# Convolution stage of a gated two-layer block: inputs loaded and layer norm statistics taken in four chunks, filter rows reversed by ScalarE and through DRAM

## The chip, the cores and the metric

The kernel runs on one core of one Trainium2 chip. The metric is device time in microseconds (us) of that core, the median of three executions; lower is better. PE is TensorE, DVE is VectorE, ACT is ScalarE, POOL is GpSimd, SP is SyncE, which here only issues DMAs. All arithmetic that matters here is fp32.

## The reference, cut to what matters

The block does, for x of 16 batches x 128 positions x 256 features, four gated residual steps. The first is the one that the change touches: a layer norm of x, and then a long convolution (written with FFTs in the reference) of products of pairs of channels.

```python
x = x + tanh(g_xattn[0]) * L0_xattn(layernorm(x), k, bias, ctx, ctx, 8)   # touched
x = x + tanh(g_ffn[0])   * L0_ffn(layernorm(x), ...)        # 32 experts, top 4
x = x + tanh(g_xattn[1]) * L1_xattn(layernorm(x), ctx, mask)
x = x + tanh(g_ffn[1])   * L1_ffn(layernorm(x), ...)        # 32 experts, top 8

def L0_xattn(v, k, bias, x1, x2, num_heads):                # 16 heads, 8 channels in each
    kv = vr[:, :, :, None, :] * x2r[:, :, None, :, :]       # 8 x 8 products a head
    y = irfft(rfft(kv, n=2 * L) * rfft(k, n=2 * L))[..., :L]   # causal, L = 256
    y = y + kv * skip
    return einsum('bhijl,bhil->bhjl', y, x1r)
```

The causal convolution of length 256 is a product with a Toeplitz matrix made of the 256 numbers of a head's filter row.

## The kernel before, in words

One core holds x in SBUF as `X`, 128 partitions x 16 tiles x 256. A tile t is a head h of the convolution: 8 channels x 16 batches on the partitions. The convolution stage walks over the 16 heads. For each head h:

- ACT normalises the tile into `xn` with `rstd` and `shift` (`v_rows`, L530). PE transposes it (L656), and ACT copies the transpose from PSUM to `vT` (`v_copy`, L518).
- DVE and POOL multiply `vT` with the context `cols`, DVE the low half (`kv_low`, L997), POOL the high half (`kv_high`, L401).
- ACT copies the head's Toeplitz block out of `toep_all` into one of two buffers `toep` (`filter_copy`, L523). The copy counts up the semaphore `A["tp"]`, and PE's `conv(h)` waits for it: six matmuls of 128 x 512 (shown as twelve records, L682) into banks 0 to 3.
- DVE multiplies the four banks with `cols` (`times_x1`, L1019) and adds halves (L1030), POOL adds the rest (`folds`, L417, L424). PE gathers over i (L692) and adds the skip part (L696); DVE gates the sum into `mixed` (`mix_out`, L1007, L1010), and POOL adds it to `X` (`add_mixed`, L410). DVE's `skip_rows` (L990) makes the skip part of the next head, and from head 4 on DVE takes the statistics that the next layer norm wants, one finished tile a head (L1043).

Each engine has its own function `stage_a(h, p)`, which issues its part for head h. On PE that is: transposes of head h+2, `conv(h+1)`, gather of head h. On ACT: `filter_copy(h)`, `v_copy(h+1)`, `v_rows(h+2)`. On DVE: `kv_low(h+1)`, `times_x1(h)` with `mix_out(h-1)` in its middle, `skip_rows(h+1)`, statistics of tile h-4. Each engine takes its instructions strictly in that written order; between engines only semaphores order the work. There is no scheduler: the code's order is the program's order. The middle heads are in hardware loops (`Fori`), the first and the last are written out.

Ahead of the stage stands a prologue. SP issues whole-tensor loads: `X` (2 MB), the Toeplitz windows of the filters (`toep_all`, 2 MB, with rows read in rising order, so that its partitions stand the wrong way round), small parameters, `cols` (2 MB), context rows `rows` (2 MB, in `big`), more parameters, the first half of the experts' weights (6 MB). PE turns `toep_all` round with eight matmuls with the anti-identity `flip` (L664), and ACT copies each result back (L508). DVE takes the statistics of all 16 tiles (L936, L954, L956); ACT takes the root (`std_of`, L503); DVE makes `rstd` with one Newton step and `shift` (L960 to L967). Between the variance and the reciprocal DVE runs `constants()`, which waits for all seven loads of `s_par2` (L940 to L946).

The last quarter of the first experts' weights shares its SBUF with `toep_all` and is loaded only when the last `filter_copy` is done.

## Time and profile before

| What | us |
|---|---|
| device time, three executions | 896.09, 899.08, 898.93 |
| median | 898.93 |
| span of the profiled execution (first to last instruction) | 888.4 |
| median less that span | 10.5 |
| busy: PE, PE weight loads, DVE, ACT, POOL | 644.9, 468.0, 522.5, 195.4, 507.9 |
| convolution stage, from the first `conv` matmul to the last addition to X | 34.19 to 152.5 |

The profiled execution's own device time is not recorded apart from the three; what lies around its span is taken as the 10.5 us to the median. The page's slices are 22.2 us wide. In the first, DMA is busy all the time and PE for three tenths; in slices three to six PE, DVE and POOL are all at 8 or 9 tenths:

```profile
PE   3599996857997898889875177664587778858740
DVE  3689997384767666666742753456665454454322
POOL 1489995003588888888875010000268888888860
PEclk9799999576999989998997586755788787797765
DMA  9960002501244444343444923350134434443347
```

### The profile page before, as it was taken

The numbers are of one execution on the slowest core, as the hardware profiler recorded it, in microseconds if no ns is written. First come the engines' busy times: TensorE is split into PE (matmuls) and PEld (weight loads), VectorE is DVE, ScalarE is ACT, GpSimd is POOL, SyncE is SP. The second block draws the span as 40 slices with busy tenths as digits, with TensorE's granted clock in tenths as the row PEclk, the third lists the DMA queues.
The fourth block names the chain that finished last, engine by engine and source line by source line (L and its number), as shares of the span: only waits on it lengthen the run. The fifth ranks groups of instructions, "written<-read, shape, count | busy, mean of one in ns | idle before, by whom it ended". The sixth has DMA issues, their size and how long they took to land.

```text
span 888.4 us, 12957 instructions
## 1 busy us (share of the span) xinstructions
PE 644.9 (73%) x2750; PEld 468.0 (53%) x2751; DVE 522.5 (59%) x1562; ACT 195.4 (22%) x564; POOL 507.9 (57%) x404
## 2 busy tenths in 40 slices
PE   3599996857997898889875177664587778858740
PEld 1255553834665565656654155663476657646630
DVE  3689997384767666666742753456665454454322
ACT  2211110112332323223221021101142222222210
POOL 1489995003588888888875010000268888888860
PEclk9799999576999989998997586755788787797765
DMA  9960002501244444343444923350134434443347
GB/s 349 402 250 0 0 18 124 190 13 37 56 73 64 69 65 63 57 68 61 76 68 53 391 103 114 147 189 0 26 77 62 66 67 67 72 64 59 60 46 285
DMA packets 50715, 89.97 MB, mean 101 GB/s; under 512 B 15521, under 2 KB 42748, under 8 KB 49026
## 3 DMA queue, kind: packets, MB, share of 16 engines
q0 software_dynamic: 28416, 32.34, 22.4%
q1 hardware_dynamic: 22274, 57.34, 16.9%
q8 instruction: 11, 0.18, 0.1%
q14 instruction: 14, 0.11, 0.0%
HBM read 63.96 MB, written 34.60 MB: 111 GB/s over the span
## 4 chain that ended last, share of the span: by engine, by line
PE 32%; DMA 22%; issue 16%; DVE 14%; POOL 11%; SPq 2%; POOLq 1%; ACT 1%; DVEq 1%; ACTq 0%
DMA acc<-X,idx_y 14%; PE bank L682 10%; POOL X L458 6%; POOL acc L468 6%; PE bank L819 5%; DMA X<-table,idx_x 5%; PE bank L740 3%; DVE big L972 2%; PE bank L834 2%; PE bank L801 2%; DMA down_b<-in_down_bias 2%; DMA scratch<-acc 2%; PE bank L692 2%; PE bank L887 1%; PE bank L905 1%
## 5 line engine op out<-in xcount | busy, mean ns | idle before, releaser
L468 POOL DMA_INDIRECT acc<-X,idx_y x148 | 236.9, 1601 | 54.6 <-issue 36.4
L458 POOL DMA_INDIRECT X<-table,idx_x x148 | 155.7, 1052 | 85.3 <-DVE idx_x L1214 40.0
L819 PE MATMUL bank<-wts,X 128*128 x592 | 173.1, 436 | 0.3 <-issue 0.3
L819 PEld LDWEIGHTS bank<-wts,X 128*128 128x128 f32 x592 | 123.2, 232 | 17.6 <-issue 3.1
L801 PE MATMUL bank<-ident,X 128*128 128x128 f32 x296 | 56.3, 320 | 54.2 <-DMA X<-table,idx_x 54.1
L682 PE MATMUL bank<-scratch,toep 128*128 128x512 f32 x192 | 89.3, 611 | 1.5 <-ACT toep L523 1.4
L792 PE MATMUL bank<-big,toep 16*128 x296 | 57.1, 316 | 40.1 <-issue 29.5
L834 PE MATMUL bank<-wts,mixed 128*128 (+1 forms) x296 | 85.4, 416 | 0.0
L480 POOL MEMSET X<- 128x1152 f32 x2 | 2.1, 1058 | 137.1 <-DMA table<-fold 137.1
L792 PEld LDWEIGHTS bank<-big,toep 16*128 16x128 f32 x296 | 41.9, 200 | 67.9 <-issue 67.9
L1253 DVE TENSOR_SCALAR X<-bank,X 128x256 f32<-128x256 f32 x148 | 64.8, 479 | 17.0 <-PE bank L834 14.6
L1249 DVE TENSOR_SCALAR idx_y<-X 128x2 int32 (+1 forms) x74 | 17.4, 235 | 95.3 <-DMA acc<-X,idx_y 73.7
L801 PEld LDWEIGHTS bank<-ident,X 128*128 128x128 f32 x296 | 35.9, 158 | 68.6 <-DMA X<-table,idx_x 65.9
L1197 DVE TENSOR_SCALAR toep<-iota_f,base,starts 16x128 f32<-16x128 f32 x148 | 48.3, 374 | 36.2 <-issue 36.1
L834 PEld LDWEIGHTS bank<-wts,mixed 128*128 128x128 f32 (+1 forms) x296 | 57.7, 217 | 6.4 <-issue 0.4
L585 ACT ACTIVATE X<-X (+1 forms) x148 | 25.0, 203 | 155.0 <-DMA X<-table,idx_x 152.0
L682 PEld LDWEIGHTS bank<-scratch,toep 128*128 128x128 f32 x192 | 35.0, 195 | 44.6 <-issue 33.4
L401 POOL TENSOR_TENSOR scratch<-vT,cols 128x1024 f32<-128x1024 f32 x16 | 34.1, 2135 | 28.3 <-ACT vT L518 28.3
L730 PE MATMUL bank<-ident,big 128*128 128x128 f32 x96 | 23.3, 409 | 36.2 <-DVE big L972 35.2
L578 ACT ACTIVATE X<-bank 128x512 f32<-128x512 f32 x74 | 43.8, 592 | 22.9 <-PE bank L801 21.9
L597 ACT ACTIVATE vT<-fold 128x256 f32<-128x256 f32 x40 | 16.7, 416 | 122.7 <-DVE fold L1225 122.7
L1225 DVE TENSOR_SCALAR fold<-bank 128x256 f32<-128x256 f32 x40 | 17.0, 425 | 44.5 <-PE bank L819 43.8
(212 smaller groups left out, 1022.3 us busy)
## 6 DMA issues: line engine op xcount, KB each, us to landing
wts<-in_experts SPq DMA_DIRECT2D x4, 3072.0 KB, 19.4
wts<-in_experts SPq DMA_DIRECT2D x4, 2560.0 KB, 15.1
acc<-no_row SPq DMA_DIRECT2D x2, 2048.0 KB, 34.7
table<-big SPq DMA_DIRECT2D x8, 512.0 KB, 3.4
acc<-X SPq DMA_DIRECT2D x2, 2048.0 KB, 9.1
X<-acc SPq DMA_DIRECT2D x8, 512.0 KB, 6.8
scratch<-acc SPq DMA_DIRECT2D x8, 512.0 KB, 7.4
X<-table,idx_x POOLq DMA_INDIRECT x148, 2.9
```

The costliest lines, as they stand in the source:

```text
L401: g.tensor_tensor(kv[:, p, 1, :].rearrange("p (b i j) -> p b i j", b=NB, i=G), vT[:, p, 1, :].rearrange("p (b i) -> p b i", i=G).unsqueeze ...
L458: g.indirect_dma_start(out=xt[:, p, t, :], out_offset=None, in_=table[m], in_offset=bass.IndirectOffsetOnAxis(ap=idx_x[:, p, t:t + 1], axi ...
L468: g.indirect_dma_start(out=acc[m][t], out_offset=bass.IndirectOffsetOnAxis(ap=idx_y[:, p, t:t + 1], axis=0), in_=y[:, p, t, :], in_offset= ...
L578: a.activation(xT[:, p, :], bank[0][:, :], ACT.Copy).then_inc(s["xt"], 1)
L682: mm = t_.matmul(bank[n][:, :], toep[:, p, (lh - k) * P:(lh - k + 1) * P], kv[:, p, k, half * 512:(half + 1) * 512], start=(k == 0), stop= ...
L740: mm = t_.matmul(bank[0][:, t * NE:(t + 1) * NE], xT_all[:, k, t * P:(t + 1) * P], rt[m][:, k * NE:(k + 1) * NE], start=(k == 0), stop=(k ...
L792: mm = t_.matmul(bank[1][:, t * WT:(t + 1) * WT], marks[:, p, t, :], big[0:NT, ds(e[t] * WT, WT)], start=True, stop=True)
L801: mm = t_.transpose(bank[0][:, (t * KB + k) * P:(t * KB + k + 1) * P], xt[:, p, t, k * P:(k + 1) * P], ident[:, :])
L819: mm = t_.matmul(dst, xT[:, p, (t * KB + k) * P:(t * KB + k + 1) * P], wts[:, ds(e[t] * width + k * 2 * I, 2 * I)], start=(m == 1 and k == ...
L834: mm = t_.matmul(bank[6 + p][:, t * D:(t + 1) * D], hT[0:I, p, t, :], wts[0:I, ds(e[t] * width + 4 * I, D)], start=True, stop=True)
L1197: last = v.tensor_scalar(marks[:, p, t, :], iota_f[0:NT, :], base[0:NT, ds(2 * v_ + t, 1)], starts[:, ds(e[t], 1)], ALU.add, ALU.is_ge)
L1253: last = v.tensor_scalar(y[:, p, t, :], bank[6 + p][:, t * D:(t + 1) * D], wt_rows[:, ds(2 * v_ + t, 1)], None, ALU.mult)
```

## The change

- The loads of `X`, `cols`, `rows` and `toep_all` are each cut into four chunks of four tiles. Chunk 0 of each is issued first, then chunk 1, then the small parameters, then chunks 2 and 3. `X` of chunk 0 has its own semaphore; the rest of chunk 0 has `s_rest0`, and all four loads of chunk c have `s_rest{c}`.
- The filter rows (16 x 384) are loaded alone, ACT copies them in reverse order (`frev`), stores them to a DRAM tensor `rev` on its own queue, and SP loads the Toeplitz windows from `rev` once that store has landed. `filter_copy` reads its block with a negative step, which ends the reversal. The eight flip matmuls on PE and the eight copies back on ACT are gone.
- Statistics of the first layer norm are taken for chunk 0 ahead of the stage, and for chunk c = 1, 2, 3 inside it: DVE's `chunk_variances(c)` stands at the end of its stage of head 4(c-1), ACT's `std_of(c)` at the end of its stage of the same head, DVE's `chunk_shifts(c)` at the end of its stage of the head after.
- DVE's work on the parameters (`parameters()`) moves from the prologue to the end of its head 3, its part of `in_bp` to the end of head 5, ACT's part of `in_bp` to the end of head 4. The product for `valid_t` moves behind the stage.
- The hardware loops of the stage are written out on every engine.

ACT's order at heads 0 to 2, where `toep` is `filter_copy` (the row after it in a head is `v_copy`, then `v_rows`), and `A_tp` is counted up by the `toep` rows. Before:

```order
L530 ACTIVATE xn<-X,shift,rstd 128x256 [waits s_shift]
L530 ACTIVATE xn<-X,shift,rstd 128x256
L518 ACTIVATE vT<-bank 128x256 [waits A_tr]
L523 ACTIVATE toep<-wts 128x256
L518 ACTIVATE vT<-bank 128x256 [waits A_tr]
L530 ACTIVATE xn<-X,shift,rstd 128x256 [waits A_skv,A_tr]
L523 ACTIVATE toep<-wts 128x256
```

And of the changed kernel, the same place:

```order
L549 ACTIVATE xn<-X,shift,rstd 128x256 [waits s_shift]
L549 ACTIVATE xn<-X,shift,rstd 128x256
L533 ACTIVATE vT<-bank 128x256 [waits A_tr]
L540 ACTIVATE toep<-wts 128x256 [waits s_rest0]
L533 ACTIVATE vT<-bank 128x256 [waits A_tr]
L549 ACTIVATE xn<-X,shift,rstd 128x256 [waits A_skv,A_tr]
L527 ACTIVATE std<-var_e 128x4 [waits s_var]
L540 ACTIVATE toep<-wts 128x256
```

A root that waits for DVE's variance (`s_var`) now stands ahead of the filter copy of head 1; the same holds at heads 4 and 8.

DVE's order at the end of head 0 and the start of head 1, where `skipv` is `skip_rows`, `fold` closes `times_x1`, and `scratch` is `kv_low`. Before:

```order
L1030 TENSOR_TENSOR fold<-prod 128x512 [waits A_z]
L990 SCALAR_TENSOR_TENSOR skipv<-xn,skc,big 128x256 [waits A_vn]
L997 TENSOR_TENSOR scratch<-vT,cols 128x1024 [waits A_y,A_vt]
L1019 TENSOR_TENSOR prod<-bank,cols 128x512 [waits A_fp,A_y] x2
L1007 SCALAR_TENSOR_TENSOR mixed<-bank,tg,big 128x256 [waits A_out]
```

Changed:

```order
L1052 TENSOR_TENSOR fold<-prod 128x512 [waits A_z]
L1010 SCALAR_TENSOR_TENSOR skipv<-xn,skc,big 128x256 [waits A_vn]
L984 BN_STATS stats<-X 128x6 [waits s_rest1]
L984 BN_STATS stats<-X 128x6 x3
L959 BN_AGGR mv<-stats 128x2 [waits s_chain]
L959 BN_AGGR mv<-stats 128x2 x3
L961 TENSOR_SCALAR var_e<-mv 128x4 [waits s_chain]
L1019 TENSOR_TENSOR scratch<-vT,cols 128x1024 [waits A_y,A_vt]
```

The variance of chunk 1 stands behind all of DVE's head 0. SP's queue at its start, before:

```order
L318 DMA X<-in_x_rows 128x4096
L320 DMA wts<-in_filt 128x16x256
L322 DMA skc<-in_skip_cols 128x16
L323 DMA gate_in<-in_gates 128x4
L324 DMA cols<-in_ctx_cols 128x4096
L325 DMA big<-in_ctx_rows 128x4096
```

Changed:

```order
L330 DMA frow<-in_filt 16x384
L315 DMA X<-in_x_rows 128x1024
L332 DMA gate_in<-in_gates 128x4
L333 DMA skc<-in_skip_cols 128x16
L320 DMA cols<-in_ctx_cols 128x2x512
L321 DMA big<-in_ctx_rows 128x1024
L326 DMA wts<-rev 128x4x256 [waits s_rev]
L315 DMA X<-in_x_rows 128x1024
```

The load of the windows, second before, now stands seventh and waits for ACT's store. The diff, cut to its core:

```diff
+        def landed(c):
+            return 48 if c == 0 else 64
...
-            sp.dma_start(X[:, :], x_rows.rearrange("p t d -> p (t d)")).then_inc(s_x, 16)
-            sp.dma_start(toep_all[:, :, :],
-                         bass.AP(tensor=filt.tensor, offset=1, ap=[[1, P], [P + D, NT], [1, D]])).then_inc(s_toep, 16)
+            def load_toep(c):
+                of = slice(c * TPC, (c + 1) * TPC)
+                sp.dma_start(toep_all[:, of, :],
+                             bass.AP(tensor=rev.tensor, offset=c * TPC * (P + D), ap=[[1, P], [P + D, TPC], [1, D]]))\
+                    .then_inc(s_rest[c], 16)
+
+            sp.dma_start(frow[:, :], filt).then_inc(s_filt, 16)
+            load_x(0)
+            sp.dma_start(gate_in[:, :], gates.partition_broadcast(P)).then_inc(s_par, 16)
             sp.dma_start(skc[:, :], skip_cols).then_inc(s_par, 16)
...
+            load_ctx(0)
+            sp.wait_ge(s_rev, 16)
+            load_toep(0)
+            load_x(1)
+            load_ctx(1)
+            load_toep(1)
...
+            act.wait_ge(s_filt, 16)
+            a.activation(frev[:, :], frow[:, ::-1], ACT.Copy).then_inc(s_frev, 1)
+            act.wait_ge(s_frev, 1)
+            act.dma_start(rev, frev[:, :]).then_inc(s_rev, 16)
...
             def filter_copy(h, p):
 
+                if h % TPC == 0:
+                    act.wait_ge(s_rest[h // TPC], landed(h // TPC))
                 wait(act, A["y"], 4 * h - 4)
-                a.activation(toep[:, p, :], toep_all[:, ds(h, 1), :].rearrange("p a n -> p (a n)"), ACT.Copy)\
+                a.activation(toep[:, p, :], toep_all[:, h, ::-1], ACT.Copy)\
                     .then_inc(A["tp"], 1)
...
             def stage_a(h, p):
                 filter_copy(h, p)
-                if not (isinstance(h, int) and h > NT - 2):
+                if h + 1 < NT:
                     v_copy(h + 1, 1 - p)
-                if not (isinstance(h, int) and h > NT - 3):
+                if h + 2 < NT:
                     v_rows(h + 2, p)
+                if h % TPC == 0 and h + TPC < NT:
+                    c = h // TPC + 1
+                    std_of(c, slice(c * TPC, (c + 1) * TPC))
+                if h == 4:
+                    act.wait_ge(s_bias, 1)
+                    a.activation(in_bp[:, :], in_b[:, :], ACT.Copy).then_inc(s_bias, 1)
...
-            pe.wait_ge(s_toep, 16)
-            for n in range(NT // 2):
-                wait(pe, A["turned"], n - 3)
-                t_.matmul(bank[n % 4][:, :], flip[:, :], toep_all[:, 2 * n:2 * n + 2, :], start=True, stop=True)\
-                    .then_inc(A["flip"], 1)
...
+            def chunk_variances(c):
+
+                dve.wait_ge(s_x[0] if c == 0 else s_rest[c], 16 if c == 0 else landed(c))
+                last = (c + 1) * TPC
+                for t in range(c * TPC, last):
+                    ins = v.bn_stats(stats[:, t, :], X[:, t * D:(t + 1) * D])
+                link(ins)
+                variances(c * TPC, last)
...
             def skip_rows(h, p):
 
+                if h % TPC == 0:
+                    dve.wait_ge(s_rest[h // TPC], landed(h // TPC))
                 dve.wait_ge(A["vn"], h + 1)
...
                     dve.wait_ge(A["x"], h - 3)
-                    v.bn_stats(stats[:, ds(h - 4, 1), :].rearrange("p a n -> p (a n)"), X[:, ds((h - 4) * D, D)])
+                    v.bn_stats(stats[:, h - 4, :], X[:, (h - 4) * D:(h - 3) * D])
+                if h % TPC == 0 and h + TPC < NT:
+                    chunk_variances(h // TPC + 1)
+                if h % TPC == 1 and h + TPC - 1 < NT:
+                    chunk_shifts(h // TPC + 1)
+                if h == 3:
+                    parameters()
+                if h == 5:
+                    dve.wait_ge(s_bias, 2)
+                    v.tensor_tensor(in_bp[NE:2 * NE, :], in_b[NE:2 * NE, :], in_bp[NE:2 * NE, :].bitcast(fp32),
+                                    ALU.subtract).then_inc(s_bias, 1)
```

## Rows read from the trace of the kernel before

**Rows 1.** Chain of waits, 0 to 110 us: start, length (us), what.

```profile
12.74 14.38 DMA down_b<-in_down_bias
27.39 2.18 DVE valid L944
...
34.19 7.65 PE bank L682 x12
...
42.06 5.15 PE bank L682 x12
...
62.26 5.18 PE bank L682 x12
67.44 0.89 PE bank L692 x8
68.33 0.43 PE bank L696 x2
...
68.98 5.18 PE bank L682 x12
...
96.18 5.39 PE bank L682 x12
```

**Rows 2.** Windows: stretch, length, busy PE, PEld, DVE, ACT, POOL, PEclk, DMA, GB/s.

```profile
42.00:55.50 13.50, 13.50 (x50) 7.39 (x49) 10.78 (x16) 2.58 (x6) 9.65 (x7) 1.00 1.08 414
...
96.20:110.00 13.80, 13.80 (x49) 7.30 (x49) 13.18 (x21) 2.60 (x7) 13.64 (x11) 1.00 0.00 0
```

**Rows 3.** Timeline, 0 to 75 us: start, length, engine, line, what, [idle before, releaser].

```profile
0.81 0.38 SPq L318 DMA_DIRECT2D X<-in_x_rows  x1
...
8.39 5.33 DVE L936 BATCH_NORM_STATS2 stats<-X 128x6 f32<-128x256 f32 x16 [8.25 <-DMA X<-in_x_rows]
...
13.77 1.17 DVE L954 BATCH_NORM_AGGREGATE mv<-stats 128x2 f32<-128x6 f32 x16
...
14.98 0.17 DVE L956 TENSOR_SCALAR var_e<-mv 128x16 f32<-128x16 f32 x1
...
15.90 1.28 ACT L503 ACT_TABLE_LOAD   x1
...
17.32 0.58 ACT L508 ACTIVATE wts<-bank 128x512 f32<-128x512 f32 x1
...
29.63 0.23 DVE L960 RECIPROCAL rstd<-std 128x16 f32<-128x16 f32 x1
...
30.74 0.18 DVE L967 SCALAR_TENSOR_TENSOR shift<-mv,rstd 128x16 f32<-128x16 f32 x1
30.95 0.41 DVE L979 TENSOR_TENSOR in_bp<-in_b,in_bp 32x256 fp32r<-32x256 f32 x1
...
32.81 4.12 DVE L997 TENSOR_TENSOR scratch<-vT,cols 128x1024 f32<-128x1024 f32 x2 [0.63 <-ACT vT L518]
...
43.21 0.48 DVE L990 SCALAR_TENSOR_TENSOR skipv<-xn,skc,big 128x256 f32<-128x256 f32 x1
```

**Rows 4.** DMA issues, 150 to 260 us: what, KB each, us to landing.

```profile
table<-big SPq DMA_DIRECT2D x4, 512.0 KB, 3.4
```

**Rows 5.** Timeline of DVE and ACT, heads 4, 5, 8 and 9.

```profile
66.60 0.40 ACT L523 ACTIVATE toep<-wts 128x256 f32 x1
...
72.58 0.41 DVE L1043 BATCH_NORM_STATS2 stats<-X 128x6 f32<-128x256 f32 x1
...
100.02 0.41 DVE L1043 BATCH_NORM_STATS2 stats<-X  x1
...
100.33 0.60 ACT L530 ACTIVATE xn<-X,shift,rstd 128x256 f32 x1 [3.72 <-DVE skipv L990]
```

**Rows 6.** Timeline of PE at the end of the stage.

```profile
147.85 1.99 PE L692 MATMUL bank<-ident,fold 128*128 128x128 f32 x8 [3.82 <-POOL fold L424]
```

**Rows 7.** Windows behind it.

```profile
147.00:148.00 1.00, 0.15 (x1) 0.15 (x2) 0.34 (x1) 0.00 (x0) 0.92 (x2) 0.99 0.00 0
148.00:149.00 1.00, 1.00 (x6) 1.00 (x7) 0.00 (x0) 0.00 (x0) 0.48 (x1) 0.50 0.00 0
...
150.00:152.00 2.00, 0.69 (x2) 0.00 (x0) 0.97 (x2) 0.00 (x0) 0.19 (x1) 0.65 0.00 0
```

More of the change, by code:

```diff
@@ L332, in _ @@
             sp.dma_start(down_b[:, :], down_bias0).then_inc(s_par2, 16)
+            for c in range(2, NCH):
+                load_x(c)
+                load_ctx(c)
+                load_toep(c)
             load_experts(0, experts0, (0, 1))
@@ L428, in stage_a @@
                 kv_high(h, p)
-                if not (isinstance(h, int) and h < 1):
+                if h >= 1:
                     folds(h - 1)
-                if not (isinstance(h, int) and h < 2):
+                if h >= 2:
                     add_mixed(h - 2, p)
-            pool.wait_ge(s_cols, 16)
-            by_two(pool, stage_a, NT, 2)
+            for h in range(NT):
+                stage_a(h, h % 2)
             folds(NT - 1)
@@ L742, in logits @@
                     return mm
+                if m == 0:
+                    pe.wait_ge(s_valid, 1)
+                    t_.matmul(bank[1][:, 0:NB], ones[0:1, :], valid[:, :], start=True, stop=True).then_inc(s_vb, 1)
                 all_transposes(s, logits)
@@ new lines, in token_stats, with chunk_shifts @@
+                inverses(n, 0, NT)
+            def chunk_variances(c):
[3 more added lines that the diff above has]
+                    ins = v.bn_stats(stats[:, t, :], X[:, t * D:(t + 1) * D])
+                link(ins)
+                variances(c * TPC, last)
+            def chunk_shifts(c):
+                first, last = c * TPC, (c + 1) * TPC
+                inverses(c, first, last)
+                v.scalar_tensor_tensor(out=shift[:, first:last], in0=mv[:, 2 * first:2 * last:2], scalar=-1.0,
+                                       in1=rstd[:, first:last], op0=ALU.mult, op1=ALU.mult).then_inc(s_shift, 1)
```

150 lines of the change are left out of this document (62 added, 88 removed).

## Prediction, before the changed kernel was run

> **What bounds the kernel now.** I read the chain of waits first, since the change touches only the first sixth of the span. Up to 34 us the chain runs through loads: it waits 14.38 us for the last small parameter load and then for DVE's reduction of 2.18 us, and only at 34.19 does the first conv matmul start [rows 1]. From there on the chain is PE: a head costs 5.18 + 0.89 + 0.43 + 0.22 of transposes = 6.72 us (62.26 to 68.98) and 6.8 to 6.9 in later heads. The windows say why it is not PE alone: in the first heads DVE is busy 10.78 of 13.50 us, in the middle of the stage DVE 13.18 and POOL 13.64 of 13.80 [rows 2]. So two things count: how early the stage starts, and what any engine is asked to do more inside it, as all three are full. Everything behind the stage (experts, second layer) is unchanged and only shifted.
>
> **The start: gained.** Two paths lead to conv(0).
>
> Statistics. The 2 MB of X took 7.44 us from issue to landing (0.81 to 8.25) [rows 3], a 512 KB transfer takes 3.4 [rows 4]. So chunk 0 of X, issued second at about 1.2, lands at 4.6. DVE first converts its constants, to about 5.1, then needs 4 bn_stats at 5.33/16 = 0.33, 4 bn_aggr at 1.17/16 = 0.07 and 0.17: variance at 7.1. ACT's table load of 1.28 runs before that, since the gates land at about 5. Root 0.25, then reciprocal to shift as before, 29.63 to 30.92 = 1.3 [rows 3]: shift at 8.7. From shift to conv(0) it was 34.19 - 30.92 = 3.3, so conv(0) could start at 12.0.
>
> Filter. Filter rows land at about 0.8 + 2.1 = 2.9 (3.4 less the 1.3 that 512 KB spend at the rate of the X load); a reversed copy of 384 columns lies between 0.40 (256 columns, [rows 5]) and 0.58 (512, [rows 3]), say 0.5; the store to DRAM, issued at 3.5, lands after 2.1 to 3.4, say at 6.5; the windows of chunk 0 (512 KB) follow at 6.6 + 3.7 = 10.3. DVE's skip_rows(0) also waits for them (`s_rest0`): 0.48, then kv_low(0), 34.19 - 32.81 = 1.4, so conv(0) at 12.2. Bounds: with nothing in the way the other path holds, 12.0. With 3.4 for each small transfer as well, windows land at 11.7, conv(0) at 13.6; if the store also queues behind the 1.5 MB already issued it is near 15.
>
> The gain is 34.2 - 12.2 = 22.0 us (19 to 22.2). The flip matmuls and copies back were under the wait for the parameters, so their removal gives nothing more.
>
> The Trainium skill, page "DMA: Bandwidth & Descriptors", section "Anatomy of one DMA — SWDGE (gpsimd) path", gives about 2.0 us fixed plus bytes at 436 GB/s for a DMA (fitted there on POOL's path), most of it the receipt of the write, with DRAM the slowest target. By it the three trips would end at an estimated 9 us, and the statistics path would hold conv(0) at 12.0. Our 3.4 us row agrees with it within 0.2.
>
> **Inside the stage: given back.** Engines take their instructions in the order written. The row of ACT at 100.33 shows it: ACT stood idle for 3.72 us for DVE's skipv, with the next filter copy, whose data was there, queued behind [rows 5]. In the changed order ACT's root of chunk c waits for DVE's variance at the end of DVE's head 0, 4 and 8, and the filter copy for conv(1), conv(5), conv(9) stands behind that root. PE has nothing else to do then: behind conv(h+1) stands the gather.
>
> *Head 0.* DVE ends it with skipv at 43.69 [rows 3]. Variances: 4 x 0.33 + 4 x 0.07 + 0.17 and handing over = 1.9 (4 x 0.41 by the bn_stats beside POOL in [rows 5]: 2.2). Root 0.25, copy 0.40, handing over 0.1: the copy is done at 46.4, where conv(1) started at 42.06 [rows 1]. Late by 4.3.
>
> *Head 4.* DVE ends it with the bn_stats at 72.99, 4.0 us after conv(5) started (68.98) [rows 1, 5]. `parameters()`, 27.39 to 29.63 = 2.3 [rows 1, 3], now sits at the end of head 3 on a full DVE, so it pushes this end. 4.0 + 2.3 + 1.9 + root 0.25 + ACT's in_bp 0.42 + copy 0.40 + 0.1 = 9.4. The in_bp price is DVE's 0.41 of half the rows as the nearest row [rows 3].
>
> *Head 8.* bn_stats end at 100.43, conv(9) started at 96.18 [rows 1, 5]: 4.25 + 1.9 + 0.25 + 0.4 + 0.1 = 6.9.
>
> Sum 20.6. These waits also hide the DVE work that causes them, so the variances and `parameters()` are not counted again.
>
> *Clock.* After 3.82 us without work PE's matmuls were slow: 8 matmuls took 1.99 us [rows 6] against 0.89 [rows 1], and the granted clock is 0.50 for 148 to about 151.4 [rows 7], 1.2 instead of 2.4 GHz, though PE worked most of that time. The stalls of 9.4 and 6.9 are longer, that of 4.3 barely. A stretch of 3.4 us at half speed loses 1.7; conv(0), which starts slow, took 7.65 against 5.18, a loss of 2.5 [rows 1]. I take 2.1 each for two and a half stalls = 5.2 (0 to 7.5).
>
> The Trainium skill, page "TensorE: Matmul & The Clock Gate", section "HAM oscillation — how this bites in real kernels", says that waits which leave the array idle make every restart run throttled, and pay for each anew. It speaks against this change, and rows 6 and 7 agree with it once; without it the sum is 5.2 less.
>
> *DVE's rest.* Three chunk_shifts of 1.3 and DVE's in_bp of 0.41 = 4.3 stand behind full heads. In the first heads DVE has spare time [rows 2], about 1 us of it usable: 3.3 left (3.0 to 4.3). v_rows of the next chunk waits for that shift, 1.3 later than before, but had about 2 us to spare (66.60 + 0.40 to 68.98). POOL's and DVE's slowing of each other (6.9 for a head against 6.72) can ease for a head or two behind each stall, worth up to 1.3; I count nothing.
>
> Loads inside: chunk 1 (2 MB behind the windows) lands near 17, wanted by DVE at 12.2 + 9.5 = 21.7; parameters and chunks 2 and 3 by about 30, wanted later. Hidden. valid_t's matmul and 0.23 us of DVE move to where both wait. Unrolling: nothing.
>
> **Sum.** -22.0 + 20.6 + 5.2 + 3.3 = +7.1 us. Span 888.4 + 7.1 = 895.5, with the 10.5 us around it 906.0; against the median 898.93 the same +7.1. Half a percent, about what the measurement can tell from no change, is 4.5 us. Its own range: -22.2 + 20.6 + 3.4 + 3.0 - 1.3 = +3.5 to -19 + 20.6 + 7.5 + 4.3 = +13.4, that is 902.4 to 912.3.
>
> **Rivals.**
> 1. *The stalls are there but PE keeps its clock.* For it: the clock stays at 0.99 until the very end of the 3.82 us of idling [rows 7], so the 4.3 us stall may pass; against: the other two are far longer. Then +7.1 - 5.2 = +1.9, 900.8.
> 2. *Faster: filter copy and root do not block.* If conv(h+1)'s block were in place in time, DVE alone would carry the extra work: 3 x (1.9 + 1.3) + 2.3 + 0.4 = 12.3 less about 2.7 of its idle time in the first heads [rows 2] = 9.6, so -22.0 + 9.6 = -12.4, 886.5. It decides where the variance is ready before conv(h+1) is due, that is if DVE ran 4.3 to 9.4 us ahead of where the rows show it. Against it: DVE ends head h 1.6 to 4.3 us behind the start of conv(h+1) in rows 1, 3 and 5. What speaks for it is only that the stage may find another rhythm.
> 3. *The filter's way through DRAM is slow*, conv(0) at 15 or later: +7.1 + 2.8 or more, 910 to 915. For it: three trips in series on a busy queue; against: little is in the queue by then.
>
> **How the numbers follow.** Forecast 0.72, rival 1 0.14, rival 2 0.06, rival 3 0.08. The predicted time is 906.0. The range reaches from rival 1's 900.8, a little lower for its own spread, to the upper part of the forecast's own: 899.5 to 911.5. Left out are rival 2 and parts of 3 and of both edges. Slower by over 0.5% (above 903.4): most of the forecast and rival 3, 0.72. Same (894.4 to 903.4): rival 1 and the low edge of the forecast, 0.21. Faster: rival 2 and a little more, 0.07.
>
> **What will show it.** Start: first conv matmul at 12 to 13 us, last released by the windows' load. Stalls: PE idle three times ahead of conv(1), conv(5), conv(9) by about 4, 9 and 7 us, released by ACT's toep copy, and ACT idle before the root, released by DVE's variance. Clock: granted 0.50 behind at least the second and third. DVE: heads with chunk_shifts at 7.2 to 7.7 us. From conv(0) to the end of the stage 147 us instead of 118. The prediction is wrong if those three gaps are missing or short, or if conv(0) starts after 15.

## The result and the profile after

The changed kernel takes 911.22 us, median of four executions (908.93 to 913.51), against 898.59 us (896.09 to 899.08) for the kernel before: ratio 1.0143, 95% interval 1.0102 to 1.0185. It is slower by 12.6 us. The profiled execution has a span of 907.1 us and a device time of 908.98. An execution now and then runs at a lower granted clock and some 1 to 2% longer; ratios leave such executions out, the medians given for the experiments do not, and of the traces only that of experiment 9 shows one.

Beside the experiments the kernel before was executed 69 times more: median 893.5 us, from 886.8 to 905.3. The four executions behind the 898.59 (896.1 to 899.1) all lie above that median. Against 893.5 the changed kernel would be 17.7 us slower, which is near the 18.7 us by which the two profiled spans differ. All four executions of the changed kernel are slower than all 73 of the kernel before, so the sign is sure, and 12.6 is the low end of what the change costs.

The cause lies in the convolution stage. It starts 17.35 us earlier and ends 17.9 us later: conv(0) at 16.84 instead of 34.19 [rows 1], the last statistics of the stage at 170.44 instead of 152.57. Behind it the span has 736.7 us instead of 735.8. From conv(0) to the end the stage takes 153.6 us, before 118.4.

Timeline of the changed kernel at its start (columns as in [rows 3]):

```profile
8.93 0.16 DVE L991 SCALAR_TENSOR_TENSOR shift<-mv,rstd 128x4 f32<-128x4 f32 x1
...
11.52 0.42 ACT L540 ACTIVATE toep<-wts 128x256 f32<-128x256 f32 x1 [0.57 <-DMA wts<-rev]
11.57 4.04 POOL L421 TENSOR_TENSOR scratch<-vT,cols 128x1024 f32<-128x1024 f32 x2 [6.99 <-DMA wts<-rev]
...
11.71 2.09 DVE L1010 SCALAR_TENSOR_TENSOR skipv<-xn,skc,big 128x256 f32<-128x256 f32 x1 [2.62 <-DMA wts<-rev]
...
13.72 4.10 DVE L1019 TENSOR_TENSOR scratch<-vT,cols 128x1024 f32<-128x1024 f32 x2
...
42.66 1.95 POOL L421 TENSOR_TENSOR scratch<-vT,cols 128x1024 f32<-128x1024 f32 x1
42.75 1.88 DVE L970 TENSOR_SCALAR newt<-newt 128x4 f32<-128x4 f32 x1
44.67 0.16 DVE L971 TENSOR_TENSOR rstd<-rstd,newt 128x4 f32<-128x4 f32 x1
```

The `shift` of chunk 0 is ready at 9.1, the filter windows only at 11.5. DVE and POOL are both released by them and start within 0.14 us of each other. Then DVE's `skipv`, an operation of 0.48 us in [rows 3], takes 2.09. The last three rows show the same between the two engines at head 1: an operation of DVE on four numbers a partition, which takes 0.17 at the start, takes 1.88 beside POOL's multiplication and ends with it.

The chain of waits of the changed kernel over the same stretch (columns as in [rows 1]):

```profile
0.82 1.78 DMA frow<-in_filt
...
3.17 4.06 DMA rev<-frev
7.25 4.25 DMA wts<-rev
...
13.72 2.98 DVE scratch L1019
```

Three trips of the filter, of 1.78, 4.06 and 4.25 us, stand on it, and then DVE's half of the products, 2.98 us, where before conv(0) started 1.4 us behind the start of that operation (32.81 to 34.19) [rows 1, 3].

PE's timeline in the stage of the changed kernel, the conv matmuls alone:

```profile
29.64 7.11 PE L692 MATMUL bank<-scratch,toep 128*128 128x512 f32 x12 [4.16 <-ACT toep L540]
38.13 5.41 PE L692 MATMUL bank<-scratch,toep 128*128 128x512 f32 x12
...
69.46 7.72 PE L692 MATMUL bank<-scratch,toep 128*128 128x512 f32 x12 [8.44 <-ACT toep L540]
...
109.58 8.13 PE L692 MATMUL bank<-scratch,toep 128*128 128x512 f32 x12 [6.33 <-ACT toep L540]
```

Three gaps of 4.16, 8.44 and 6.33 us, each ended by ACT's filter copy, and behind each a conv of 7.1 to 8.1 us where the one after takes 5.4. That the copy was not late by its own fault is read in the waits (0 to 165 us; the columns are sum, count and longest in us):

```profile
ACT std L527 <- DVE var_e L961: 33.5, 3, 14.6
PE bank L692 <- ACT toep L540: 18.9, 3, 8.4
```

ACT stands 33.5 us in three roots, waiting for DVE's variance, and the copy stands behind the root. Windows of the first gap (PE idle from 25.5 to 29.64) and its slow conv, of the second gap, and of the end of the slow conv behind that (columns as in [rows 2]):

```profile
26.00:28.00 2.00, 0.00 (x0) 0.00 (x0) 1.99 (x5) 0.00 (x0) 0.90 (x1) 1.00 1.03 377
...
30.00:32.00 2.00, 2.00 (x3) 0.72 (x3) 1.45 (x2) 0.65 (x2) 2.00 (x1) 0.50 0.97 418
...
64.00:66.00 2.00, 0.00 (x0) 0.00 (x0) 1.97 (x3) 0.00 (x0) 1.92 (x3) 0.50 0.00 0
...
76.00:78.00 2.00, 2.00 (x12) 1.36 (x11) 0.00 (x0) 0.00 (x0) 0.00 (x0) 1.00 0.00 0
```

In the gaps PE does nothing and DVE is busy throughout. In the first, the granted clock still stands at 1.00 (2.4 GHz) and falls to 0.50 (1.2 GHz) between 29 and 30, as PE starts again; in the longer second one it has fallen within the gap, and it is back at 1.00 at 76.

One more conv is slow, and no gap stands ahead of it, only waits of about 1 us:

```profile
87.91 7.02 PE L692 MATMUL bank<-scratch,toep 128*128 128x512 f32 x12 [1.32 <-DVE prod L1041]
```

The granted clock is 0.50 from 88 to 90. Experiment 3 has the same waits at this conv, keeps a clock of 1.00 and takes 5.77 us for it, so 1.2 us of this head are the clock.

Where the 35.2 us that the stage grew came from, by the distances between the starts of one conv and the next, each less the same distance of before:

| distances | us longer | what it holds |
|---|---|---|
| conv(0)-(1), (4)-(5), (8)-(9) | 5.1, 8.7, 6.5 = 20.3 | the three gaps |
| conv(1)-(2), (5)-(6), (9)-(10) | 1.8, 2.4, 2.5 = 6.7 | the slow conv behind each |
| (2)-(3), (3)-(4), (6)-(7), (7)-(8), (10)-(11), (11)-(12) | 2.0, 0.45, 2.55, 1.5, 2.0, 0.3 = 8.8 | DVE's shifts and `in_bp`, 7.6; the clock at conv(7), 1.2 |
| all later | -0.5 | |

### The profile page after: what moved, and what is told of

It reads as the page before. It is cut to its first block, busy times and chain, and to the rows that moved or that the text cites. A ratio compares the mean times of both kernels' runs of the same rounds, so it can differ in the third digit from the quotient of the medians.

```text
span 907.1 us, 12633 instructions
## 1 busy us (share of the span) xinstructions
PE 647.1 (71%) x2734; PEld 468.1 (52%) x2735; DVE 529.6 (58%) x1582; ACT 191.4 (21%) x560; POOL 503.1 (55%) x404
## 4 chain that ended last, share of the span: by engine, by line
PE 28%; DMA 19%; DVE 19%; issue 18%; POOL 12%; POOLq 1%; ACT 1%; DVEq 1%; SPq 0%; ACTq 0%
DMA acc<-X,idx_y 13%; PE bank L692 8%; POOL acc L488 6%; POOL X L478 6%; PE bank L825 5%; DMA X<-table,idx_x 4%; PE bank L743 3%; DVE big L996 2%; DVE prod L1041 2%; DMA scratch<-acc 2%; PE bank L840 2%; PE bank L807 2%; PE bank L893 1%; PE bank L911 1%; DVE stats L942 1%
## 5 line engine op out<-in xcount | busy, mean ns | idle before, releaser
L825 PEld LDWEIGHTS bank<-wts,X 128*128 128x128 f32 x592 | 124.1, 234 | 17.7 <-issue 3.1
L692 PE MATMUL bank<-scratch,toep 128*128 128x512 f32 x192 | 98.4, 664 | 28.0 <-ACT toep L540 18.9
L692 PEld LDWEIGHTS bank<-scratch,toep 128*128 128x128 f32 x192 | 38.6, 213 | 77.5 <-issue 52.7
L500 POOL MEMSET X<- 128x1152 f32 x2 | 2.1, 1059 | 136.0 <-DMA table<-fold 136.0
L1279 DVE TENSOR_SCALAR X<-bank,X 128x256 f32<-128x256 f32 x148 | 64.8, 479 | 16.9 <-PE bank L840 14.9
L1223 DVE TENSOR_SCALAR toep<-iota_f,base,starts 16x128 f32<-16x128 f32 x148 | 48.0, 367 | 35.4 <-issue 35.2
L1041 DVE TENSOR_TENSOR prod<-bank,cols 128x512 f32<-128x512 f32 x64 | 41.4, 680 | 10.2 <-PE bank L692 10.2
L444 POOL TENSOR_TENSOR fold<-fold 128x256 f32<-128x256 f32 x32 | 27.0, 848 | 28.8 <-DVE fold L1052 17.7
## 6 DMA issues: line engine op xcount, KB each, us to landing
wts<-in_experts SPq DMA_DIRECT2D x4, 3072.0 KB, 18.3
```

The source lines that it names most:

```text
L692: mm = t_.matmul(bank[n][:, :], toep[:, p, (lh - k) * P:(lh - k + 1) * P], kv[:, p, k, half * 512:(half + 1) * 512], start=(k == 0), stop= ...
L825: mm = t_.matmul(dst, xT[:, p, (t * KB + k) * P:(t * KB + k + 1) * P], wts[:, ds(e[t] * width + k * 2 * I, 2 * I)], start=(m == 1 and k == ...
L1041: v.tensor_tensor(prod[:, lh, half * 512:(half + 1) * 512].rearrange("p (n j) -> p n j", j=G), bank[n][:, :].rearrange("p (n j) -> p n j", ...
L1223: last = v.tensor_scalar(marks[:, p, t, :], iota_f[0:NT, :], base[0:NT, ds(2 * v_ + t, 1)], starts[:, ds(e[t], 1)], ALU.add, ALU.is_ge)
L1279: last = v.tensor_scalar(y[:, p, t, :], bank[6 + p][:, t * D:(t + 1) * D], wt_rows[:, ds(2 * v_ + t, 1)], None, ALU.mult)
```

## The experiments

In all of them conv(0)'s start and the end of the stage (start of its last statistics) are given, as the changed kernel has them at 16.84 and 170.44. "Inside" is the difference of the two: before 118.4, changed 153.6. Ratios are to the kernel before, executed beside each experiment. The spans differ by some us from one execution to the next behind the stage, while the gaps and heads inside it repeat to about 0.1 us from trace to trace; so a mechanism is judged by the stage and a kernel by its ratio. The start of conv(0) moves with the landing of the windows, which lies between 11.4 and 12.9 us in the ten traces that load them by way of `rev`.

### 1. The root behind the filter copy

```diff
                 filter_copy(h, p)
+                if h % TPC == 1 and h + TPC - 1 < NT:
+                    c = h // TPC + 1
+                    std_of(c, slice(c * TPC, (c + 1) * TPC))
                 if h + 1 < NT:
...
-                if h % TPC == 0 and h + TPC < NT:
-                    c = h // TPC + 1
-                    std_of(c, slice(c * TPC, (c + 1) * TPC))
```

> The changed kernel with one thing moved: ACT's root of chunk 1, 2, 3 stands behind the filter copy of the next head, no longer ahead of it. Theory (the root's wait holds the filter copy back): the PE gaps ahead of conv(1), conv(5), conv(9), 4.16 + 8.44 + 6.33 us, go, and with them most of the slow-clock restarts (about 7 us); DVE's own work then shows instead (variances and parameters, 1.9 x 3 + 2.3, less what was idle), so -18 to -22 us against the changed kernel, about 890, faster than the kernel before. Rival (DVE's added work itself is the price, the gaps only show it): under 8 us gained, above 903.

Measured: 889.40 us, ratio to before 0.9933 (0.9902 to 0.9965). conv(0) 18.26 (the windows landed at 12.9 here, not 11.5), end 153.54, inside 135.3: 18.3 less than the changed kernel. PE's timeline of this kernel at the place of the first gap:

```profile
18.26 7.00 PE L692 MATMUL bank<-scratch,toep 128*128 128x512 f32 x12 [7.34 <-DVE scratch L1019]
...
25.31 5.32 PE L692 MATMUL bank<-scratch,toep 128*128 128x512 f32 x12
```

conv(1) follows conv(0) without a gap and at full speed. One line's place in ACT's order cost more than the whole loss. What is left, 16.9 us more inside the stage than before the change, is DVE's added work and what follows from it: experiments 9 and 12 take most of it away. Some 5 us of it are the clock, since conv(3), conv(7) and conv(11) take 7.1, 7.0 and 7.1 us here, behind short waits of PE.

### 2. The shifts ahead of the gating

```diff
+                    if n == 1 and h % TPC == 1 and h + TPC - 1 < NT:
+                        chunk_shifts(h // TPC + 1)
                     if n == 1 and h >= 1:
                         mix_out(h - 1, 1 - p)
...
-                if h % TPC == 1 and h + TPC - 1 < NT:
-                    chunk_shifts(h // TPC + 1)
```

> The changed kernel, with DVE's chunk_shifts moved from the end of heads 1, 5, 9 into the middle of the head, ahead of mix_out, where DVE waits 4 us for PE's gather and POOL mostly idles too. Theory (the small operations are held up by POOL's multiplications, 0.65 and 1.88 us instead of 0.17, so chunk_shifts costs 3.6 us and not the 1.3 that I summed): the two long ones go back to 0.2, heads 1, 5, 9 lose their extra 1.8 to 2.4 us each, 5 to 6 us gained, about 905.5. Rival (the extra time of these heads comes from the rhythm that the stalls leave behind): under 2 us gained.

Measured: 902.80 us, ratio 1.0094 (1.0055 to 1.0133). conv(0) 16.69, end 160.74, inside 144.05: 9.5 less. DVE's timeline of this kernel at head 1:

```profile
33.48 1.25 DVE L968 TENSOR_TENSOR newt<-rstd 128x4 f32<-128x4 f32 x1
...
34.95 0.17 DVE L970 TENSOR_SCALAR newt<-newt 128x4 f32<-128x4 f32 x1
```

Here the shifts met only one held operation, of 1.25 us, and the line that took 1.88 in the changed kernel took 0.17. On DVE that saves 1.4 us in this chunk (0.48 + 0.65 + 1.88 against 1.25 + 0.16 + 0.17). The stage gained 9.5, more than twice what three such chunks make, because the shifts have also left the end of the head, where DVE is full. They now lie where DVE stood idle in the changed kernel:

```profile
38.11 0.49 DVE L1029 SCALAR_TENSOR_TENSOR mixed<-bank,tg,big 128x256 f32<-128x256 f32 x1 [4.07 <-PE bank L706]
```

The six distances in the table's third row come out at 6.8 to 7.0, as before the change, which is 8.7 of the 9.5; the slow conv(7) is gone with them (5.6 us).

### 3. PE kept busy through the gaps

```diff
+                if h in (0, 4, 8):
+                    wait(pe, A["z"], 4 * h + 1)
+                for _ in range({0: 18, 4: 38, 8: 28}.get(h, 0)):
+                    t_.matmul(bank[0][:, 0:P], ident[:, :], same_b[:, :], start=True, stop=True)
                 if h + 1 < NT:
                     conv(h + 1, 1 - p)
```

> The changed kernel with added matmuls of constants (128x128, overwritten afterwards) on PE ahead of conv(1), conv(5), conv(9): 18, 38 and 28 of them, about as long as the stalls. Theory (the stalls also cost the slow clock behind them): conv(1), conv(5), conv(9) take 5.2 to 5.4 us instead of 7.11, 7.72 and 8.13, the granted clock stays at 1.00, 6 to 7 us gained, about 904.5. Rival (the clock costs nothing as DVE is the one that is late there): nothing gained.

Measured: 903.46 us, ratio 1.0101 (1.0069 to 1.0132). conv(0) 18.02, end 164.55, inside 146.5: 7.1 less. PE's timeline of this kernel in the first gap:

```profile
26.30 4.18 PE L717 MATMUL bank<-same_b,ident 128*128 128x128 f32 x36
...
30.62 5.42 PE L692 MATMUL bank<-scratch,toep 128*128 128x512 f32 x12
```

The added wait keeps the added matmuls off bank 0 until DVE has read it. They fill the gap, and conv(1) takes 5.42 instead of 7.11, conv(5) 5.32 instead of 7.72, conv(9) 5.42 instead of 8.13. So the slow convs are the clock. The distances behind the gaps are 6.8 us shorter in sum and that of conv(7) 1.2; against this the added matmuls run past the end of the second and third gap by 1.1, so 7.1 remain.

### 4. DVE ahead of POOL at head 0

```diff
+                if h == 0:
+                    pool.wait_ge(A["kv0"], 1)
                 wait(pool, A["vt"], h + 1)
```

> The changed kernel, with POOL's first multiplication (head 0) waiting for DVE's first (kv_low(0)). Theory (both wait for the windows of the filter, POOL gets under way first, and DVE's skipv of 2.09 us and kv_low of 2.98 us are held up by POOL's reads and writes, where they took 0.48 and 1.4 before): skipv back to 0.48, kv_low(0) to about 1.4, conv(0) at 13.5 to 14 instead of 16.84, about 3 us gained in all. Rival (the loads that fill SBUF at that time slow DVE): the two keep their 2.1 and 3 us, nothing gained or a little lost.

Measured: 910.63 us, ratio 1.0148 (1.0105 to 1.019). conv(0) 14.26, end 168.95, inside 154.7. Timeline of this kernel:

```profile
12.49 0.48 DVE L1012 SCALAR_TENSOR_TENSOR skipv<-xn,skc,big 128x256 f32<-128x256 f32 x1 [3.54 <-DMA wts<-rev]
...
12.89 2.35 DVE L1021 TENSOR_TENSOR scratch<-vT,cols 128x1024 f32<-128x1024 f32 x2
...
14.26 4.71 POOL L423 TENSOR_TENSOR scratch<-vT,cols 128x1024 f32<-128x1024 f32 x2 [9.69 <-DVE scratch L1021]
```

With POOL kept away `skipv` takes 0.48 again and conv(0) follows the windows by 2.0 us (12.28 to 14.26) instead of 5.3 (11.50 to 16.84). So the extra 3.4 us at the start were DVE and POOL colliding. The same figures return in every trace, whenever the windows land: conv(0) follows them by 5.3 us in the changed kernel and in experiments 1, 2, 3, 5 and 6, by 2.0 in 4, 7 and 9, where DVE goes first. But the stage's end moved only by 1.5: POOL's half came 2.7 us later. For the total it makes no difference that can be measured.

### 5. Windows loaded straight from the filter

```diff
-                             bass.AP(tensor=rev.tensor, offset=c * TPC * (P + D), ap=[[1, P], [P + D, TPC], [1, D]]))\
+                             bass.AP(tensor=filt.tensor, offset=c * TPC * (P + D), ap=[[1, P], [P + D, TPC], [1, D]]))\
...
-            sp.wait_ge(s_rev, 16)
...
-            act.dma_start(rev, frev[:, :]).then_inc(s_rev, 16)
```

> The changed kernel without the store to DRAM and without SP's wait for it: the windows are loaded straight from the filter as it came, so the filter is applied in the wrong order; all other work is the same. Theory (the round trip through DRAM, 3.17 to 11.50, holds the start): the windows land by about 8, conv(0) starts at 12.5 to 13, the statistics path then being the last, instead of 16.84; 4 us gained, stage end near 166.5. Rival (the slow skipv and kv_low beside POOL hold it whatever lands when): conv(0) not before 15, under 2 us gained.

Measured: 919.25 us, ratio 1.0251 (1.018 to 1.0322). conv(0) 17.33, end 172.22. Timeline of this kernel:

```profile
12.01 0.42 ACT L537 ACTIVATE toep<-wts 128x256 f32<-128x256 f32 x1 [1.36 <-DMA wts<-in_filt]
```

Here my theory fell. The windows were issued at 4.0 instead of 7.25 and still landed at 12.0, inside the 11.4 to 12.9 of the traces that keep the trip. The trip through DRAM is on the chain of waits of the changed kernel, but taking it away gains nothing that shows beside that spread. (Behind the stage this kernel works on other data, so its total says little.)

### 6. The same, and chunk 1 held back

```diff
             load_toep(0)
+            sp.wait_ge(s_rest[0], 48)
             load_x(1)
```

> The windows loaded straight from the filter, as in the run without the round trip (filter applied in the wrong order), and SP issues the loads of chunk 1 only when cols, rows and windows of chunk 0 have landed. Theory (the traffic of chunk 1 is what held the windows in that run, issued at about 4 and landed at 12.0): they land at 8 to 9, DVE's skipv starts at 9.7 as soon as xn is there. Rival (transfers of chunk 0 alone are this slow, 1 KB pieces and a start at 80 to 260 GB/s): they still land at 10.5 or later.

Measured, one execution: 918.84 us. conv(0) 16.83. Timeline of this kernel:

```profile
4.03 0.43 SPq L326 DMA_DIRECT2D wts<-in_filt  x1
...
11.51 0.34 SPq L315 DMA_DIRECT2D X<-in_x_rows  x1
11.51 0.42 ACT L538 ACTIVATE toep<-wts 128x256 f32<-128x256 f32 x1 [0.82 <-DMA wts<-in_filt]
```

Nothing else is in the queue, and the four loads of chunk 0 still end at 11.5. So it was not chunk 1 that crowded the windows either: 2 MB in pieces of 512 KB are that slow at the start. Two windows of the changed kernel:

```profile
3.00:5.00 2.00, 0.00 (x0) 0.00 (x0) 0.38 (x3) 0.14 (x1) 1.45 (x5) 1.00 0.69 203
5.00:7.00 2.00, 0.00 (x0) 0.00 (x0) 1.68 (x8) 0.81 (x2) 0.00 (x0) 1.00 0.88 259
```

and of the kernel before, where whole tensors are loaded:

```profile
3.00:5.00 2.00, 0.00 (x0) 0.00 (x0) 0.00 (x0) 0.00 (x0) 1.45 (x5) 1.00 0.91 385
5.00:7.00 2.00, 0.00 (x0) 0.00 (x0) 0.00 (x0) 0.00 (x0) 0.00 (x0) 1.00 0.95 410
```

The DMA engines were busy 69 and 88% of the time and moved 203 and 259 GB/s, against 385 and 410. What in the chunks makes them slow (the length of their contiguous pieces, a quarter of before for `X` and `rows`, or the many transfers in flight) was not taken apart.

### 7. Root behind the copy, DVE first, shifts early

Experiments 1, 2 and 4 in one kernel, to see whether they add.

> The changed kernel with the root behind the filter copy, DVE first at head 0, and chunk_shifts ahead of mix_out. Theory (three separate causes that add up): start at 14.3 to 15.5, inside the stage 135.3 us (root moved alone) less 4 to 5 for the shifts = about 131, stage end at 145 to 146.5 against 152.6 before and 170.4 changed; about 0.8% faster than the kernel before. Rival (with PE never waiting, DVE is full and has no idle place for the shifts, so moving them gives nothing): inside the stage still 135, end at 150.

Measured: 887.62 us, ratio 0.9927 (0.9885 to 0.9968). conv(0) 13.48, end 149.50, inside 136.0, against 135.3 with the root alone. So the 9.5 us of experiment 2 are gone, and the rival held: with PE no longer waiting in the gaps, DVE has no idle place for the shifts. PE's timeline of this kernel shows what they cost instead:

```profile
32.80 5.23 PE L694 MATMUL bank<-scratch,toep 128*128 128x512 f32 x8 [2.62 <-DVE prod L1043]
```

Conv(2) stops in its middle for a bank that DVE reads only behind the shifts; conv(6) and conv(10) wait 3.02 and 3.01 us in the same way. In experiment 1 they do not, but there conv(3), conv(7) and conv(11) run slow, at 7.0 to 7.1 us against 5.4 to 5.6 here, and the two come out nearly even. The end moved 4.0 us against experiment 1, but its start moved 4.8 (1.4 of it the windows' landing); the start is the whole gain.

### 8. The kernel before without the wait for parameters

```diff
-                dve.wait_ge(s_par2, 16 * 7)
...
+            def parameters():
+                dve.wait_ge(s_par2, 16 * 7)
...
+            parameters()
             mix_out(NT - 1, 1)
```

In the kernel before, the work on the parameters, on `in_bp` and on `valid_t` moves to the stage's end.

> The kernel before, with whole loads and flip matmuls, and one thing of the change alone: DVE's and ACT's work on the parameters, and the valid_t product, stand at the end of the stage, so that nothing ahead of conv(0) waits for the parameters. Theory (part of the start is gained by that alone): the stage starts when the context rows have landed, issued 9.55, landing after 16.4: conv(0) at about 28 instead of 34.2, stage length as before, 5 to 6 us gained, about 888. Rival (the whole gain of the start needs the chunks): conv(0) after 32, under 2 us.

Measured: 888.92 us, ratio 0.9947 (0.9916 to 0.9978). conv(0) 31.02, end 149.51: both 3.1 earlier. The start had been expected at 28. Timeline of this kernel:

```profile
25.74 2.25 DVE L986 SCALAR_TENSOR_TENSOR skipv<-xn,skc,big 128x256 f32<-128x256 f32 x1 [7.35 <-DMA big<-in_ctx_rows]
25.75 4.04 POOL L401 TENSOR_TENSOR scratch<-vT,cols 128x1024 f32<-128x1024 f32 x2 [21.20 <-ACT vT L516]
```

The two engines start together and collide here too, in the old layout, which puts 1.8 us on `skipv` and 1.7 on `kv_low` (3.1 from its start to conv(0) instead of 1.4). So the collision is no trait of the chunks. It does not need a common release either: here the landing of the rows releases DVE and ACT's `vT` releases POOL, 0.01 us apart. The wait for the parameters was worth 3.1 us of the start, no more, since the context rows release DVE only at 25.7 and the collision takes 3.5 us behind that.

### 9. Parameters at the stage's end

```diff
-                if h == 3:
-                    parameters()
-                if h == 5:
-                    dve.wait_ge(s_bias, 2)
...
+            parameters()
             mix_out(NT - 1, 1)
+            dve.wait_ge(s_bias, 2)
```

Experiment 7 with this edit, and ACT's part of `in_bp` at its end as well.

> As the three together, and the parameters' reduction of 2.27 us with its neighbours moved from head 3 to the end of the stage, where DVE waits 3.4 us for the last gather. Theory (DVE is the bound inside the stage, every us taken from it shows): 2.3 to 2.7 us less inside the stage than with the three together. Rival (PE's 6.72 us a head takes over): under 1 us.

Measured: 891.74 us, ratio 0.9934 (0.9891 to 0.9976). conv(0) 14.35, end 147.88, inside 133.5: 2.5 less than experiment 7. The stage holds the theory; the total does not show it, as 2.5 us is less than the width of the intervals.

### 10. The windows on a semaphore of their own

```diff
-            return 48 if c == 0 else 64
+            return 32 if c == 0 else 64
...
-                    .then_inc(s_rest[c], 16)
+                    .then_inc(s_win0 if c == 0 else s_rest[c], 16)
...
-                if h == 0:
-                    pool.wait_ge(A["kv0"], 1)
...
-                    act.wait_ge(s_rest[h // TPC], landed(h // TPC))
+                    act.wait_ge(s_win0 if h == 0 else s_rest[h // TPC], 16 if h == 0 else landed(h // TPC))
```

In chunk 0 only ACT's filter copy needs the windows; DVE and POOL need `cols` and `rows`. Experiment 9 with this edit and without POOL's wait of experiment 4.

> As the one before, but instead of POOL waiting for DVE, the windows of chunk 0 have a semaphore of their own that only the filter copy waits for, so that DVE and POOL multiply while the windows are on their way. Theory (DVE and POOL need 3 to 5 us ahead of conv(0) and don't need the windows): conv(0) 0.6 us after the windows land, at 12.1 to 13.7, 2 us earlier than with POOL waiting, if DVE again gets under way first. Rival (POOL's first multiplication then blocks DVE's at 10.6 already and conv(0) still waits for it): conv(0) at 14 or later.

Measured: 882.50 us, ratio 0.9856 (0.9787 to 0.9925). conv(0) 12.23, end 145.82, inside 133.6. Timeline of this kernel:

```profile
9.75 0.48 DVE L1010 SCALAR_TENSOR_TENSOR skipv<-xn,skc,big 128x256 f32<-128x256 f32 x1 [0.91 <-DMA big<-in_ctx_rows]
...
10.81 1.22 DVE L1019 TENSOR_TENSOR scratch<-vT,cols 128x1024 f32<-128x1024 f32 x1 [0.57 <-ACT vT L534]
...
11.76 0.42 ACT L541 ACTIVATE toep<-wts 128x256 f32<-128x256 f32 x1 [1.06 <-DMA wts<-rev]
12.23 7.73 PE L692 MATMUL bank<-scratch,toep 128*128 128x512 f32 x12 [1.52 <-ACT toep L541]
```

DVE's work now lies under the windows' load, and conv(0) starts 0.5 us behind their landing. That this is the 12.2 of my prediction is in part luck: the windows landed at 11.7 here, and in experiments 11 and 12, with the same start and the same 0.5 us, at 12.9 and 12.5. This keeps all of the computation and beats both kernels.

### 11. The shifts late again

Experiment 10 with the shifts back at the head's end.

> As the run with the semaphore of its own, but chunk_shifts back at the end of heads 1, 5, 9 as in the changed kernel. Theory (ahead of mix_out the same small operations are blocked by POOL too, and delay the mix on which PE's gather and conv depend: heads of 9.6 and 11.7 us): inside the stage 132 to 133 us instead of 133.6, end at about 145. Rival (the early place was right, as with the stalls): heads 1, 5, 9 get longer, end after 148.

Measured: 887.43 us, ratio 0.9916 (0.9876 to 0.9956). conv(0) 13.36, end 146.92, inside 133.6, the same to a tenth. Neither guess held. With no gap behind them it makes no difference which of the two places the shifts have; DVE's timeline of this kernel at head 1 shows why they cannot dodge POOL, which is busy there most of the time:

```profile
31.46 0.17 DVE L966 RECIPROCAL rstd<-std 128x4 f32<-128x4 f32 x1
...
32.17 0.65 DVE L969 TENSOR_TENSOR newt<-newt,var_e 128x4 f32<-128x4 f32 x1
32.85 1.88 DVE L970 TENSOR_SCALAR newt<-newt 128x4 f32<-128x4 f32 x1
...
34.96 0.16 DVE L991 SCALAR_TENSOR_TENSOR shift<-mv,rstd 128x4 f32<-128x4 f32 x1
```

### 12. Without the Newton step

```diff
-                inverses(c, first, last)
+                if c == 0:
+                    inverses(c, first, last)
+                else:
+                    dve.wait_ge(s_sd, c + 1)
+                    link(v.reciprocal(rstd[:, first:last], std[:, first:last]))
```

Experiment 11 without the refinement of `rstd` for chunks 1 to 3: four operations on four numbers a partition less in each.

> As the previous run, without the Newton step on the reciprocal roots of chunks 1 to 3 (four operations of 0.16 us each, three times; the numbers come out a little less exact). Theory (each is blocked while POOL multiplies, 0.5 to 1.9 us): the three places shrink from 3.6 to about 1 us each, 5 to 8 us off the stage. Rival (they cost what they cost alone): 4 x 0.2 x 3 = 2.4 us.

Measured: 871.79 us, ratio 0.9748 (0.9694 to 0.9803). conv(0) 12.97, end 135.35, inside 122.4: 11.2 less than experiment 11, more than I had expected. DVE's timeline of this kernel at the same place:

```profile
30.42 0.17 DVE L994 RECIPROCAL rstd<-std 128x4 f32<-128x4 f32 x1
...
31.02 1.21 DVE L1023 TENSOR_TENSOR scratch<-vT,cols 128x1024 f32<-128x1024 f32 x1
```

From the reciprocal to `kv_low` it is 0.60 us, in experiment 11 it is 3.6 (31.46 to 35.04). The distances between the convs place the 11.2: the three heads with shifts are 2.3 us shorter each, 7.0 in all, within the expected 5 to 8. Another 3.3 are the clock: conv(7) and conv(11) took 7.08 each in experiment 11, conv(7) at a granted 0.50 from 70 to 72, and take 5.4 here. Most of the rest, 0.7, is conv(0), 7.19 us instead of 7.85. Alone, by the rows at the start (8.13 to 8.93), these operations take 0.8 us a chunk, 2.4 in all.

## Why the prediction was right and where it was wrong

The forecast named the mechanism of the loss, its three places, and the sign, and the time came out within the stated range, 0.3 us below its upper edge. Its sum did not: by the trace the stage ends 17.9 us later, where the sum said 7.1 and allowed 3.5 to 13.4. One of its own signs of being wrong came true, conv(0) after 15. The heads with shifts took 8.8, 9.35 and 8.8 us instead of 7.2 to 7.7, and conv(0) was released by DVE's product and not by the windows. Against the sum's own steps:

| step | predicted | measured |
|---|---|---|
| start of conv(0) | 12.2, so -22.0 | 16.84, so -17.35 |
| three gaps | 20.6 | 20.3 |
| clock | 5.2 | 7.9 (6.7 behind the gaps, 1.2 at conv(7)) |
| DVE's rest | 3.3 | 7.6 |
| later heads | 0 | -0.5 |
| sum | +7.1 | +17.9 |

**The gaps: right.** PE stood idle 4.16, 8.44 and 6.33 us against 4.3, 9.4 and 6.9, released by ACT's copy, ACT behind the root. Experiment 1 removes root and gaps together. The order listings alone gave the place; the size came from where DVE stood at the end of heads 0, 4 and 8 in [rows 1, 3, 5].

**The start: mis-sized by 4.65 us.** 1.2 of it is the landing of the windows, 11.50 instead of 10.3: the store took 4.06 us where I had put 3.0, and the load 4.25 where I had put 3.7, while the store was issued 0.3 early. The chunks came at 200 to 260 GB/s in the first microseconds, where I had used rows of transfers that ran faster [rows 3, 4]. The estimate of about 9 us, which the prediction worked out from the fixed cost in the Trainium skill, page "DMA: Bandwidth & Descriptors", section "Anatomy of one DMA — SWDGE (gpsimd) path", lay still further off. The other 3.4 are the terms "0.48, then kv_low(0), 1.4": they took 2.09 and 2.98 because POOL had started 0.14 us earlier. I had taken both prices from rows where DVE had started first (`kv_low` at 32.81, POOL at 32.87 us; `skipv` at 43.21, POOL at 43.37), and did not ask what else the semaphore `s_rest0` releases. Experiment 4 gives the two prices back (0.48, and 1.4 from `kv_low` to conv(0)), and experiment 10 reaches 12.23.

**The clock: mis-sized by 2.7 us.** I counted two and a half stalls of 2.1; the shortest, of 4.16 us, lost the clock as well, which makes 6.7: conv(1), conv(5) and conv(9) took 7.11, 7.72 and 8.13 against 5.4. The other 1.2 is conv(7), slow behind waits of about 1 us, which the sum put at nothing. Rival 1, that PE keeps its clock, fell. It rested on [rows 7], where the clock was still 0.99 in the last microsecond of 3.82 us of idleness. The first gap repeats those rows: 1.00 until 29, and 0.50 from 30 on, with PE at work again. That the clock stands through an idle time did not mean that the work behind it kept it, and the row of 148 to 149 had shown so.

**DVE's rest: mis-sized by 4.3 us, with the start the largest error.** The step that failed is "three chunk_shifts of 1.3". The price came from the prologue, where POOL stands still; inside the stage they took 3.6, 3.3 and 3.3 us (the rows of experiment 11 show such a chain, 31.46 to 35.04; that of the changed kernel at head 1 has the same 1.88), as POOL was at work beside them. POOL was busy 13.64 of 13.80 us in [rows 2], which I had before me. In the table's third row the heads with shifts grew by 2.0, 2.55 and 2.0. Experiments 9 (2.5 for parameters and `in_bp`) and 12 (7.0 for the Newton steps, without the clock) price the parts of DVE's added work where no gap hides anything. The Trainium skill, page "SBUF — State Buffer", section "SBUF: two separate sides", says that VectorE and GpSimd share a pair of ports, that a VectorE operation in a two-port mode or with two inputs in SBUF competes for it with GpSimd, that whichever starts first has it for the whole instruction, and that the other is blocked. The rows of 42.66 to 44.67 agree, with DVE's operation ending within 0.02 us of POOL's (44.63 and 44.61); which mode it ran in, no trace shows. Had I priced each of the three chunks at one multiplication of POOL more, by its row near 2 us, the sum would have been about +13, an estimate.

**The time around the span: wrong, and it helped.** I put 10.5 us around the span. Executions for which both are recorded have 1.7 to 2.2 in the kernel before and 1.9 in the changed one (908.98 less 907.1); two executions of the kernel before with a span of 888.4 took 890.42 and 890.53. So the profiled execution was near 890.5, not one of the four timed. It lay 3 us under the median of the 69 later ones, and the four timed ones 2.6 to 5.5 us over it. That is luck, and it is why 906.0 missed 911.22 by only 5.2 while the sum missed the trace by 10.8: the medians differ by 12.6 where the two traces differ by 18.7. The changed kernel fell within the range by its base and not by its sum. Ten of the experiments (all but 5 and 6) show the same: the change by the ratio is 0 to 7 us better than the difference of the stage's ends against that trace, 3.3 on average. What differs behind the stage from one execution to the next stays open.

**Rivals 2 and 3.** Rival 2 was faster by about 12 if filter copy and root do not block. Experiment 1 is that kernel, and its stage ended 1.0 us later than before, not 12.4 earlier. Its start was 6.1 us later than the 12.2 I had put there and its inside 7.3 us longer than the rival's 9.6, so the rival shared the forecast's errors at the start, in the shifts and in the clock. Rival 3, the filter's way through DRAM: conv(0) at 16.84 is in its range, and the time 911.22 too; but its mechanism is not what did it, since without that way (experiments 5 and 6) conv(0) starts at 17.33 and 16.83.

## What to carry to other kernels

Where a small operation that waits is put into an in-order queue, look at what stands behind it: here one root of 0.2 us, placed ahead of a copy instead of behind it, cost 18 us. Price an operation of VectorE from a row in which GpSimd is as busy as it will be at the new place: here a chain of six tiny operations took nearly three times its price alone. And give each consumer a semaphore for what it needs itself, since one that covers more both delays and releases two engines into each other.
